# Moving the sum of a node's own message by one tile in a three-layer graph kernel

### Which function is being tuned?

```python
ht = jnp.einsum('nd,rdo->nro', h, W_rel[l])
h_rel = jax.ops.segment_sum(ht[src, etype], dst, num_segments=n) + h @ W_loop[l] + b_rel[l]
z = (h @ W_gat[l]).reshape(n, H, DH)
e = leaky_relu(el[src] + er[dst], 0.2)          # el, er: z times attn_l, attn_r
alpha = softmax of e over the edges of each dst
h_gat = segment_sum(alpha[:, :, None] * z[src], dst) + b_gat[l]
hc = jnp.concatenate([h_rel, h_gat], axis=1) @ W_fuse + b_fuse
if l == 0:
    hc = hc * sigmoid(concatenate([hc, tw_mean]) @ W_gate + b_gate)
h = relu(hc)
# after the last layer: layernorm(x + h)
```

### Which lines change?

Before, the own messages of tile t-2 are added at the start of tile t, between the staging of T's indices and group H, and those of the last two tiles at the end of the layer. After, the own messages of tile t-1 are added within tile t: behind group M1 where the tile has one, and otherwise behind group T, ahead of `end_tile`. Those of the last tile are added at the end of the layer. The number of additions and what each does stay the same.

```diff
             def tile(l, t, first=False):
                 n, pairs, in_first = load_slots(dve, t)
                 in_tail = bits(dve, n, PAIR - 1)
                 stage_this_tail(t, in_tail, in_first)
-                if not first and l < L - 1:
-                    with dve.If(t > 1):
-                        add_own_messages(l, dve.snap(n_picked, min_val=0, max_val=T - 1))
-                        dve.reg_add(n_picked, n_picked, 1)
                 start_tile(l, t)
                 group("H", first=True, meanwhile=lambda: stage_next_head(t), own_gathered=l == 0)
                 if not first:
                     epilogue(l, dve.snap(n_last, min_val=0, max_val=T - 1))
                 with dve.If(in_first > 1):
                     group("M1")
+                    if not first:
+                        add_own_messages(l, dve.snap(n_last, min_val=0, max_val=T - 1))
                     with dve.If(in_first > 2):
                         group("M2")
...
                 if first:
                     merge_halves(l)
                 else:
+                    if l < L - 1:
+                        with dve.If(in_first < 2):
+                            add_own_messages(l, dve.snap(n_last, min_val=0, max_val=T - 1))
                     dve.reg_add(n_last, n_last, 1)
                 end_tile(t)
...
                 epilogue(l, T - 1)
-                add_own_messages(l, T - 2)
                 add_own_messages(l, T - 1)
```

More of the change, by code:

```diff
@@ L1559, in _ @@
             n_last = counter(dve, "v_last_tile", 0)
-            n_picked = counter(dve, "v_picked", 0)
             def tile(l, t, first=False):
@@ L1614, in _ @@
                 dve.reg_mov(n_last, 0)
-                dve.reg_mov(n_picked, 0)
                 tile(l, 0, first=True)
```

### Where does the old version spend its time?

How to read it: one execution, slowest core, us unless ns; L and a number is a source line. 1 busy time by engine, 2 the same in 40 slices (tenths; PEclk the granted TensorE clock), 3 DMA queues, 4 the chain that set the end, 5 groups by cost and what they waited for, 6 DMA issues and landing times.

```text
span 3526.3 us, 18859 instructions
## 1 busy us (share of the span) xinstructions
PE 694.9 (20%) x1897; PEld 374.5 (11%) x1897; DVE 2691.4 (76%) x3453; ACT 432.6 (12%) x813; POOL 2519.2 (71%) x2595
## 2 busy tenths in 40 slices
PE   7851112112122221111111111222000000000000
PEld 5420001001011110000000000111000000000000
DVE  7627777888777885787788778887577778777786
ACT  3530110111111111011111111111000000000000
POOL 1457777777777774777777777775677777777766
PEclk9965555555555555555555555555555555555555
DMA  7774444444444443444444444544443333333332
GB/s 272 315 241 127 126 150 147 147 148 145 149 150 148 147 157 114 127 140 136 147 148 148 147 147 148 165 146 138 118 106 107 106 107 106 106 107 106 105 99 77
DMA packets 140989, 499.73 MB, mean 142 GB/s; under 512 B 43525, under 2 KB 50250, under 8 KB 131362
## 3 DMA queue, kind: packets, MB, share of 16 engines
q0 software_dynamic: 127776, 438.20, 42.7%
q1 hardware_dynamic: 13186, 61.26, 4.5%
HBM read 334.80 MB, written 164.52 MB: 142 GB/s over the span
## 4 chain that ended last, share of the span: by engine, by line
POOL 40%; issue 31%; DVE 12%; DMA 7%; PE 4%; POOLq 3%; DVEq 1%; SPq 1%; ACT 1%; ACTq 0%
POOL meta_nat L614 17%; POOL late L614 13%; POOL scratch L614 8%; DVE acc L1439 3%; DMA late<-table,stage_mid 2%; DVE late L1435 2%; PE ps_table L918 2%; DMA scratch<-table,stage_tail 1%; DMA meta_nat<-table,stage_head 1%; DVE meta_nat L1435 1%; DMA table<-rows 1%; DVE scratch L1435 1%; POOL table L699 1%; POOLq L389 1%; DMA table<-rows,stage_id 1%
## 5 line engine op out<-in xcount | busy, mean ns | idle before, releaser
L614 POOL DMA_INDIRECT meta_nat<-table,stage_head x1200 | 1192.3, 994 | 393.8 <-issue 370.8
L614 POOL DMA_INDIRECT late<-table,stage_mid x624 | 602.8, 966 | 190.1 <-issue 189.1
L614 POOL DMA_INDIRECT scratch<-table,stage_tail x579 | 548.1, 947 | 183.6 <-issue 182.1
L1057 PE MATMUL ps_mix<-ident,hr 128*128 128x128 f32 x75 | 35.5, 473 | 1823.3 <-DVE hg L1463 1823.3
L816 ACT ACTIVATE ps_cnt<-logit 128x68 f32<-128x68 f32 x183 | 42.3, 231 | 2794.5 <-DVE logit L1421 2793.4
L1439 DVE TENSOR_REDUCE acc<-meta_nat 128x132 f32<-128x2244 f32 x75 | 306.6, 4089 | 7.7
L1429 DVE TENSOR_REDUCE acc<-meta_nat 128x128 f32<-128x2048 f32 (+1 forms) x75 | 288.2, 3843 | 0.0
L1081 PE MATMUL ps_table<-wrel,hT 128*128 128x512 f32 x400 | 268.7, 834 | 0.0
L1439 DVE TENSOR_REDUCE acc<-scratch 128x132 f32<-128x2112 f32 (+1 forms) x69 | 213.5, 3094 | 7.1
L1429 DVE TENSOR_REDUCE acc<-scratch 128x128 f32<-128x2048 f32 (+1 forms) x69 | 208.7, 3025 | 8.8
L1057 PEld LDWEIGHTS ps_mix<-ident,hr 128*128 128x128 f32 x75 | 13.6, 181 | 1872.0 <-DVE hg L1463 1872.0
(11 more groups left out here) (261 smaller groups left out, 2018.8 us busy)
## 6 DMA issues: line engine op xcount, KB each, us to landing
table<-rows SPq DMA_DIRECT2D x25, 2080.0 KB, 7.1
meta_nat<-table,stage_head POOLq DMA_INDIRECT x1225, 2.8
late<-table,stage_mid POOLq DMA_INDIRECT x624, 2.8
scratch<-table,stage_tail POOLq DMA_INDIRECT x579, 2.8
meta<-meta_ranked SPq DMA_DIRECT2D x1, 2449.5 KB, 14.8
wrel<-in_L_gnn_W_rel POOLq DMA_DIRECT2D x2, 1024.0 KB, 13.6
meta_nat<-in_x SPq DMA_DIRECT2D x1, 832.0 KB, 19.7
table<-rows,stage_id POOLq DMA_INDIRECT x50, 7.9
```

The lines of the kernel that those rows point to most:

```text
L614: pool.indirect_dma_start(out=slots[b][:, k, :], out_offset=None, in_=table[l % 2], in_offset=bass.IndirectOffsetOnAxis(ap=index, axis=0)) ...
L1057: pe.transpose(mix[0], hr[:], ident[:])
```

### How fast was the old version?

| | |
|---|---|
| time, median of 3 runs | 3527.91 us (3527.84 to 3531.61) |
| the profiled execution | 3527.84 us, span 3526.3 us |
| VectorE (DVE) busy | 2691.4 us, 76% |
| GpSimd (POOL) busy | 2519.2 us, 71% |
| TensorE (PE) busy | 694.9 us, 20% |
| ScalarE (ACT) busy | 432.6 us, 12% |
| chain that ended last | POOL 40%, issue 31%, DVE 12%, DMA 7%, PE 4% |

### What did the forecast say?

The prediction took POOL's issue of gathers to set the pace outside the ends of layers. It added 10 us for late staging and 10 us for layer ends to 3528 us, giving 3548 us, between 3533 and 3560.

### What happened to the run time?

Slower: a run takes 0.95% more time than it did.

The kernel after takes 3563.11 us (median of 4 runs, 3561.27 to 3566.29), beside 3529.76 us for the kernel before (3527.84 to 3531.81): ratio 1.0095, with a 95% interval of 1.0078 to 1.0113. It is slower by 33 us, where 20 us were forecast, and 3 us above the top of the forecast range.

A forecast was written before the change was run, and what follows sets the result against it.

The forecast's parts named there:

- GpSimd's issue of gathers sets the pace and VectorE has slack: Outside layer ends, POOL's gather issue was said to fill the time (386 gathers in 500 us), leaving VectorE slack.
- that term: Tiles without M1: staging 6.4 us later against 4.7 us slack, short by about 1.7 us; 5 us a layer, 10 in all.
- The number of tail slots: Tiles without M1: with 13 or more tail slots the shortfall was put nearer 0.6 us or nothing.
- The chain at the end of a layer: Own sum of tile 23 ahead of tile 24's reciprocal delays everything after; 6 us first layer, about 4 second, 10 us.
- The tiles with M1 were forecast to gain and cost nothing: Moving the own sum (6.4 us with gaps) in tiles with M1 was to change nothing, since VectorE has slack there.
- The way to the other side: Late tiles: move frees POOL's 0.9 to 3.3 us waits for H, some 8 us a layer, about 3512 us; faster: 0.08.

### Why the prediction had the direction right and the size wrong

**The main cause.** The kernel is slower because the own sum (the three VectorE instructions, 6.4 us, that add a node's own message) now stands, in the tiles without a group M1, between the end of the sums of the tail group T and the staging of the next tile's tail indices, for which GpSimd (POOL) waits. That closes a loop: landing of T, 11.6 us of sums, 6.4 us of own sum, 4 us of end and clearing, the staging, 1.6 us until T's first gather, T's gathers, landing. The start of T's sums in tiles 16 and 17 of the second layer, before and then after:

```profile
2148.14 0.26 DVE L1411 TENSOR_TENSOR raw<-scratch,er_cur 128x60 f32<-128x60 f32 x1 [5.15 <-DMA scratch<-table,stage_tail]
...
2187.03 0.26 DVE L1411 TENSOR_TENSOR raw<-scratch,er_cur 128x60 f32<-128x60 f32 x1 [4.21 <-DMA scratch<-table,stage_tail]
```

```profile
2168.40 0.26 DVE L1411 TENSOR_TENSOR raw<-scratch,er_cur 128x60 f32<-128x60 f32 x1 [8.33 <-DMA scratch<-table,stage_tail]
...
2211.61 0.26 DVE L1411 TENSOR_TENSOR raw<-scratch,er_cur 128x60 f32<-128x60 f32 x1 [8.76 <-DMA scratch<-table,stage_tail]
```

From landing to landing that is 43.2 us, where POOL's own pace had given 38.9 us. The stages without M1 cost 35.2 us in the two layers; with 10.9 us at the ends of the layers and 9.7 us gained in the tiles with M1 that makes the 36.4 us between the two traces. 6.7 of the 35.2 us fall on the first tile without M1, tile 14: the tile ahead of it has M1 but no tail group, so its own sum, though behind M1, is also the last work ahead of the staging. With the sum put behind the staging again in every tile after which it would delay it, and left in its new place in the other tiles with M1, the stages without M1 took 397.5 and 386.8 us, as before (397.3 and 386.8 us), and the kernel took 3521.1 us instead of 3563.1 us.

**That GpSimd's issue of gathers sets the pace and VectorE has slack: right for the tiles with M1, and the step that failed for the others.** The prediction took the slack of one tile from the trace of before (staging at 2280.6, first tail gather at 2285.4, which is 4.8 us and was read as 4.7), subtracted it from 6.4 us, and booked 1.7 us there, 0.6 us or nothing in other tiles, 5 us a layer. Measured were 13.1 and 22.1 us. Three things were wrong with that term:

- T's first gather can't start at the staging, but 1.60 us behind it, as in tiles 14 to 23 of the second layer of the kernel after. The real slack was 3.2 us and the shortfall 3.2 us, nearly twice as much.
- The delay was treated as one of single tiles. It is one of a loop: the late tail lands late, so the next staging is later still, counted from the old schedule, and the shortfall comes again in the next tile. From tile 16 to tile 20 of the second layer the period grew by 3.6, 4.3, 1.9, 3.1 and 1.9 us.
- The number of tail slots was said to lessen it. T's gathers stand in both loops and cancel, and the trace of before had 4.7 us of slack in tiles with 13, 14 and 15 slots too. What lessens it is a tile that VectorE already paced: from tile 22 on, where POOL waited for group H's sums before, the period grew by only 0.1 to 0.8 us.

The second layer loses more than the first because POOL's loop there is a gather shorter: the first layer gathers each node's own row too, 1.25 us more per tile. From tile 15 to tile 21 the period grew by 2.6 us on average in the second layer and by 1.3 us in the first. The prediction had made nothing of it.

**The chain at the end of a layer: right.** Forecast were 6 and 4 us for the own sum ahead of the last reciprocal, from which features, products and the last store follow; measured were 6.1 and 4.7 us. With the sum behind that reciprocal (`end_tile`) in all tiles without M1 the ends were 1.9 us above and 0.2 us below those of before. But that kernel still took 3564.4 us, so this chain is 11 of the 36 us and not the main cause.

**The tiles with M1 were forecast to gain and cost nothing; they gained 9.7 us.** The place of the own sum matters to POOL though VectorE has slack. The own sum's first instruction, the product of `rows[0]` with the 0/1 mask, reads two operands in SBUF, and a gather issued while it ran ended 0.82 us behind it. In the old place the product mostly began 0.5 to 0.9 us after a gather had started, and the next one was stretched by about 1.6 us; in the new one it mostly begins about 0.1 us after, that gather still ends on time, and the next is stretched by 1.0 us. The timeline of tile 5 of the first layer, before, and of tile 4, after, with the own sum of tile 3 in both:

```profile
488.01 2.28 DVE L1476 TENSOR_TENSOR own_rows<-rows,own_hot 128x2048 f32<-128x2048 f32 x1
488.48 2.63 POOL L614 DMA_INDIRECT meta_nat<-table,stage_head  x1 [0.30 <-issue]
```

```profile
477.21 0.95 POOL L614 DMA_INDIRECT meta_nat<-table,stage_head  x1 [0.30 <-issue]
477.29 2.27 DVE L1476 TENSOR_TENSOR own_rows<-rows,own_hot 128x2048 f32<-128x2048 f32 x1
478.46 1.92 POOL L614 DMA_INDIRECT meta_nat<-table,stage_head  x1 [0.30 <-issue]
```

This gain is of phase, not of order. With the mask moved from SBUF to PSUM in the kernel before and in the kernel after, where nothing is stretched, the tiles with M1 of the second layer took 606.0 us in the old place and 606.9 us in the new one, and those of the first 621.0 and 622.9 us. The sizes agree: the stretch in these tiles fell from 39 to 27 us, and 12 us less the 2.8 us that the new place costs without any stretch leaves 9 us, beside 9.7 us measured. It is also fickle, since it hangs on where in POOL's cycle of 1.25 us a gather the product begins: four kernels with the new place in all or most of these tiles gained 9.7, 7.3, 6.3 and 5.9 us in their traces.

**The way to the other side.** The strongest case for a faster kernel was that the move would free POOL's waits for group H's sums in late tiles, worth 16 us. It did not come true. In these tiles the sum stands ahead of H in either order. POOL's wait for H of tile 24 in the second layer went from 3.31 us to 1.88 us, since T's gathers, which come ahead of it, fell back by 1.4 us more than group H's sums did.

The forecast of 20 us over was made of 10 for the ends (10.9 measured), 10 for the staging (35.2) and nothing for the tiles with M1 (-9.7). Two misses of opposite sign left 33 us, or 3563 us, above a range that ended at 3560 us. What stays open is why the first tail gather comes 1.60 us behind the staging; POOL's branches lie between the two, but no run took them away.

### What carries over to other kernels?

When work moves ahead of a hand-over to another engine, don't subtract the slack of one iteration: write down both loops (this engine's, from landing to landing, and the other's), with the start-up of the waiting engine in it, and multiply the difference by the iterations in which the moved loop is the longer one. Put filler work on an engine behind what others wait for, and check that in every shape of tile: here one tile without a tail group kept 6.8 us of the loss. And look at VectorE products with two operands in SBUF where GpSimd gathers all the time: here one of the two moved to PSUM was worth 69 us, twice what the change lost.

### What did the runs show of the hardware?

- A VectorE product of 128x2048 with both operands in SBUF (2.28 us) held the GpSimd gathers that were issued while it ran: in the traces before and after these ended 0.82 us behind the product and showed up to 3.08 us instead of 0.95 us, while one begun up to 0.9 us ahead of the product ended on time. Two begun 0.00 and 0.02 us behind its start ended on time too, and there the product took 2.33 and 2.34 us; otherwise it lost nothing. With one operand in PSUM it took the same 2.28 us and no gather was stretched; the kernel went from 3531.9 to 3462.4 us. The Trainium skill, "SBUF — State Buffer", section "Who interferes with whom", says that a VectorE instruction with two SBUF inputs contends with a GpSimd instruction that reads SBUF, and one with at most one such input outside the two-port modes does not; by that rule, the traces agree. The same section supposes that descriptor generation is not held up by such a product, since it needs the write interface; for these indirect gathers, whose indices lie in SBUF, the stretch of 0.9 to 2.1 us is measured, and the measurement decides.
- GpSimd's first gather behind its wait for VectorE's staging started 1.60 us after the start of that staging in the second layer, and 1.6 to 1.7 us in the first; between two gathers in a row 0.30 us passed.
